# One cross-attention and mixture-of-experts stack: the second layer's expert tiles fetch and send their own rows

## The edit

`route1`, `experts1` and `combine` become one block, `ffn1`.

- Before: 48 indirect scatters of the rows to slots, then plain loads and stores by tile, then 48 indirect gathers. After: the normalised rows go to DRAM in token order, three batches during the attention and the last behind it. For every slot a source row and a target row are computed: one-hot matrices of a slot's place in its tile (ROWHOT) and of its tile (EQ, multiplied by the token's partition number and by the number of its column, COLHOT) are multiplied on PE, and VectorE decodes the sums. Tile by tile GpSimd gathers the source rows and scatters the results to a row for each (token, choice).
- The results come back with four plain loads.
- The shared network is computed for two batches ahead of the experts and for two behind them.
- W2 and half of W1 are loaded at the end of the attention, by fixed places in memory (ROOM), together with the shared weights. The tables B1 and F2B are loaded behind the one-hot products and behind the second batch of the shared network.
- The DRAM that must be zeroed shrinks from 12 pieces of 1 MB and a rest to 5.

```diff
+KBYTE = 256
+ROOM = {
+    "B1": 0, "XF": 0, "OT": 16, "ONT": 24, "QS": 30, "KS": 46, "VA": 62, "PT": 94,
+    "XN": 126, "XFT": 134, "parts": 150, "wv": 158, "wq": 160, "XNT": 162, "YG0": 166, "OSB": 174, "end": 176,
+    "rowhot": 0, "eq": 12, "routing": 16, "W2": 30, "XS": 60, "XST": 64, "W1": 66, "s1": 126,
+    "F2B": 142, "ATS": 150, "GES": 158, "YG": 66, "ATS2": 114, "GES2": 122, "ATS3": 30,
+    "colhot": 162, "HB": 162, "GE": 166, "A": 168, "AT": 170, "YS": 172,
+}
...
+        def store_rows(eng, b, stored):
+            eng.wait_ge(post.done, TPB * (b + 1))
+            ts = slice(b * TPB, (b + 1) * TPB)
+            eng.dma_start(env.xf1[:, :].rearrange("(p t) d -> p t d", t=NT)[:, ts, :], XF[:, ts, :]).then_inc(stored, 16)
...
+                if b and j == GPB1 - 1:
+                    store_rows(sp, b - 1, env.xf_stored)
+                if g == 9:
+                    ring.freed(sp, ("xn", BATCH - 1))
+                    sp.dma_start(env.s1[:, :, :], ins["s_fc1T"].rearrange("(k p) f -> p k f", p=P)).then_inc(env.s1_loaded, 16)
+            sp.wait_ge(at.s2_ready, 4 * TPB * NG)
+            for k in range(FF1 // P):
+                sp.dma_start(env.W2[:, k, :, :], ins["fc2T"].rearrange("e (k p) d -> k p e d", p=P)[k]).then_inc(env.w2_loaded, 16)
+            sp.wait_ge(at.pv_done, 2 * TPB * NG)
+            load_w1(sp, env, ins, 0)
...
+            pool.wait_ge(ring.ready, ring.number["po", BATCH - 1, 1] + 1)
+            pool.dma_start(env.s2[:, :, :], ins["s_fc2T"].rearrange("(j p) d -> p j d", p=P)).then_inc(env.s2_loaded, 16)
+            store_rows(pool, BATCH - 1, env.xf_last)
...
-            pool.wait_ge(slots_done, 1)
-            for t in range(NT):
-                for k in range(K1):
-                    pool.indirect_dma_start(
-                        out=env.xs1[:, :], out_offset=bass.IndirectOffsetOnAxis(ap=env.slot1[:, k, t:t + 1], axis=0),
-                        in_=XF[:, t, :], in_offset=None).then_inc(env.scattered, 16)
-            pool.wait_ge(env.scattered, 16 * NT * (K0 + K1))
...
+            load_w1(sp, env, ins, 1)
+            sp.wait_ge(weights_done, 1)
+            sp.wait_ge(ids_ready, 1)
+            sp.dma_start(B1[:, :, :], ins["fc1_b"].partition_broadcast(P)).then_inc(env.b1_loaded, 16)
+            sp.wait_ge(ys_ready, 2 * TPB)
+            sp.dma_start(F2B[:, :, :], ins["fc2_b"].partition_broadcast(P)).then_inc(env.f2b_loaded, 16)
+
+            for c in range(DEEP):
+                sp.wait_ge(y_stored[c], 16 * ((TILES1 - c + DEEP - 1) // DEEP))
+            sp.wait_ge(h_ready, TILES1)
+            rows = env.yk[:, :].rearrange("(p k t) d -> p k t d", k=K1, t=NT)
+            for c in range(BATCH):
+                ts = slice(c * TPB, (c + 1) * TPB)
+                sp.dma_start(YG[:, :, ts, :], rows[:, :, ts, :]).then_inc(yg_loaded[c], 16)
+            for t in range(0, NT, 2):
+                sp.wait_ge(added, K1 * (t + 2))
+                sp.dma_start(out.rearrange("(t p) d -> p t d", p=P)[:, t:t + 2, :], X[:, t:t + 2, :]).then_inc(sent, 16)
+            sp.wait_ge(sent, 16 * (NT // 2))
 
         @block.gpsimd
         def _(pool):
-            def step(r, c):
-                j = r * DEEP + c
+            pool.iota(part_no[:, :], [[0, 1]], base=0, channel_multiplier=1, allow_small_or_imprecise_dtypes=True)
+            pool.iota(tile_no[:, :, :].rearrange("p k t -> p (k t)"), [[1, K1 * NT]], base=1, channel_multiplier=0,
+                      allow_small_or_imprecise_dtypes=True).then_inc(consts, 1)
+            pool.wait_ge(env.s2_loaded, 16)
+            pool.wait_ge(env.small_loaded, 64)
+            for j in range(JS):
+                pool.tensor_scalar(s2[:, j, :], s2[:, j, :], env.smul[:, j:j + 1], None, ALU.mult).then_inc(folded, 1)
+            pool.wait_ge(consts, 1)
+            for k in range(K1):
+                pool.wait_ge(eq_done, k + 1)
+                pool.tensor_tensor(COLHOT[:, k, :, 1, :], EQ[:, k % 2, :, :],
+                                   tile_no[:, k, :].unsqueeze(2).to_broadcast([P, NT, TILES1]), ALU.mult).then_inc(hi_done, 1)
+
+            def gather(j):
+                if j >= DEEP:
+                    pool.wait_ge(xt_ready, j - DEEP + 1)
+                pool.indirect_dma_start(
+                    out=XS[:, j % DEEP, :], out_offset=None, in_=env.xf1[:, :],
+                    in_offset=bass.IndirectOffsetOnAxis(ap=source[:, j:j + 1], axis=0)).then_inc(xs_loaded[j % DEEP], 16)
+
+            def scatter(j):
                 pool.wait_ge(y_done, j + 1)
-                pool.dma_start(ys_tiles[j], YS[:, c, :]).then_inc(y_stored[c], 16)
-
-            steps(pool, step)
+                pool.indirect_dma_start(
+                    out=env.yk[:, :], out_offset=bass.IndirectOffsetOnAxis(ap=target[:, j:j + 1], axis=0),
+                    in_=YS[:, j % DEEP, :], in_offset=None, bounds_check=K1 * TOK - 1, oob_is_err=False,
+                ).then_inc(y_stored[j % DEEP], 16)
+
+            pool.wait_ge(env.xf_stored, 16 * (BATCH - 1))
+            pool.wait_ge(env.xf_last, 16)
+            pool.wait_ge(decoded, 1)
+            for j in range(TILES1):
+                gather(j)
+                if j == 0:
+                    pool.wait_ge(decoded, 2)
+                if j >= LAG:
+                    scatter(j - LAG)
+            for j in range(TILES1 - LAG, TILES1):
+                scatter(j)
             for c in range(DEEP):
                 pool.wait_ge(y_stored[c], 16 * ((TILES1 - c + DEEP - 1) // DEEP))
 
         @block.tensor
...
+            def numbers(k):
+                pe.wait_ge(rowhot_done, k + 1)
+                pe.wait_ge(lo_done, k + 1)
+                pe.wait_ge(hi_done, k + 1)
+                for t in range(NT):
+                    m = pe.matmul(ids, ROWHOT[:, k, t, :], COLHOT[:, k, t, :, :].rearrange("p a i -> p (a i)"),
+                                  start=(k == 0 and t == 0), stop=(k == K1 - 1 and t == NT - 1))
+                if k == K1 - 1:
+                    m.then_inc(ids_ready, 1)
+
+            pe.wait_ge(env.s1_loaded, 16)
+            pe.wait_ge(env.small_loaded, 64)
+            shared_in(0, range(2))
+            pe.wait_ge(run_done, 1)
+            pe.matmul(rk[:, 0:NT, :], env.before[:, :], w.all[:, :, :], start=True, stop=False)
+            pe.matmul(rk[:, 0:NT, :], env.ones[:, :], w.run[:, 0:NT, :], start=False, stop=True)
+            pe.matmul(rk[:, NT, :], env.ones[:, :], w.run[:, NT, :], start=True, stop=True).then_inc(rk_ready, 1)
+            shared_in(0, range(2, JS))
+            numbers(0)
+            shared_out(0, range(1))
+            numbers(1)
+            shared_out(0, range(1, 2))
+            numbers(2)
+            shared_out(0, range(2, TPB))
+            shared_in(1, range(JS))
+            shared_out(1, range(TPB))
+
...
+            pe.wait_ge(w2_scaled, 1)
+            pe.wait_ge(decoded, 2)
+            pe.wait_ge(shared_done, 2 * TPB)
...
+            shared_in(2, range(1))
             turn_back(r, c)
             second(r, c - 1)
+            pe.wait_ge(hb_done, TILES1)
+            shared_in(2, range(1, 2))
             second(r, c)
+            shared_in(2, range(2, JS))
+            shared_in(3, range(2))
+            pe.wait_ge(y_done, TILES1)
+            shared_out(2, range(TPB))
+            shared_in(3, range(2, JS))
+            shared_out(3, range(TPB))
 
         @block.scalar
...
+            def low(k):
+                act.wait_ge(eq_done, k + 1)
+                act.activation(COLHOT[:, k, :, 0, :], EQ[:, k % 2, :, :], ACT.Copy, scale=part_no[:, 0:1]).then_inc(lo_done, 1)
+
+            gelu(0, range(2))
+            act.wait_ge(env.w2_loaded, 16 * KF)
+            scale(range(8))
+            gelu(0, range(2, JS))
+            act.wait_ge(consts, 1)
+            low(0)
+            scale(range(8, 12))
+            low(1)
+            scale(range(12, 16))
+            low(2)
+            scale(range(16, KF * E1)).then_inc(w2_scaled, 1)
+            gelu(1, range(JS))
+
             def turn(r, c):
...
+            link(dve.tensor_copy(si[:, :, :], w.slot[:, :, :]))
+            dve.tensor_scalar(pi[:, :, :], si[:, :, :], P - 1, None, ALU.bitwise_and)
+            link(dve.tensor_scalar(qi[:, :, :], si[:, :, :], 7, None, ALU.logical_shift_right))
+            dve.tensor_copy(pf[:, :, :], pi[:, :, :])
+            link(dve.tensor_copy(qf[:, :, :], qi[:, :, :]))
+            dve.wait_ge(env.xf_stored, 16 * (BATCH - 1))
+            dve.wait_ge(env.xf_last, 16)
+            for k in range(K1):
+                if k == 2:
+                    dve.wait_ge(lo_done, 1)
+                    dve.wait_ge(hi_done, 1)
+                dve.tensor_tensor(EQ[:, k % 2, :, :], env.iota[:, 0:TILES1].unsqueeze(1).to_broadcast([P, NT, TILES1]),
+                                  qf[:, k, :].unsqueeze(2).to_broadcast([P, NT, TILES1]), ALU.is_equal).then_inc(eq_done, 1)
```

(170 more changed lines are left out.)

234 lines of the change are left out of this document (67 added, 167 removed).

## The computation

```python
logits = xt @ gate_w.T
scores = jax.nn.softmax(logits, axis=-1)
topk_w, topk_idx = jax.lax.top_k(scores, 3)
topk_w = topk_w / (jnp.sum(topk_w, axis=-1, keepdims=True) + 1e-20)
comb = jnp.zeros((T, 15)).at[jnp.arange(T)[:, None], topk_idx].add(topk_w)
h = jnp.einsum('td,efd->etf', xt, fc1_w) + fc1_b[:, None, :]       # 2 * 256 wide
a = gelu(h[..., 256:]) * h[..., :256] * geglu_mult[:, None, :]
yexp = jnp.einsum('etf,edf->etd', a, fc2_w) + fc2_b[:, None, :]
y = jnp.einsum('etd,te->td', yexp, comb)
hs = xt @ s_fc1_w.T + s_fc1_b                                      # 2 * 512 wide
ys = (gelu(hs[..., 512:]) * hs[..., :512] * s_geglu_mult) @ s_fc2_w.T + s_fc2_b
out = x + y + ys
```

## The kernel as it stood

| | us |
|---|---|
| median of three runs | 1500.29 |
| the profiled execution's own time | 1496.91 |
| its span in the profile | 1494.4 |
| TensorE (PE) busy | 1138.6 (76%) |
| VectorE (DVE) busy | 765.8 |
| ScalarE (ACT) busy | 516.2 |
| GpSimd (POOL) busy | 443.9 |
| mean granted clock of TensorE | 0.865 of 2.4 GHz |

### One profiled run, no edit

How to read it: one execution, slowest core, us unless ns; L and a number is a source line. 1 busy time by engine, 2 the same in 40 slices (tenths; PEclk the granted TensorE clock), 3 DMA queues, 4 the chain that set the end, 5 groups by cost and what they waited for, 6 DMA issues and landing times. The chain is left out here.

```text
span 1494.4 us, 20868 instructions
## 1 busy us (share of the span) xinstructions
PE 1138.6 (76%) x6676; PEld 764.5 (51%) x6677; DVE 765.8 (51%) x1557; ACT 516.2 (35%) x1080; POOL 443.9 (30%) x498
## 2 busy tenths in 40 slices
PE   5589926509999999997678889888562989999900
PEld 4234415209999999997423344434331545555500
DVE  2699386206555566543578676761600224444423
ACT  1248703105434455431226555664102112323200
POOL 3022036623322333211661541110174001111156
PEclk9779955759999999999769989998785999999955
DMA  3253013552332233301534423210664022222134
GB/s 121 77 213 152 23 37 98 152 176 77 120 90 92 73 106 119 103 19 44 169 95 108 114 44 86 44 24 1 218 248 168 0 95 81 81 81 81 60 103 133
DMA packets 87808, 146.65 MB, mean 98 GB/s; under 512 B 16730, under 2 KB 53680, under 8 KB 85942
## 3 DMA queue, kind: packets, MB, share of 16 engines
q1 hardware_dynamic: 75206, 103.75, 22.5%
q0 software_dynamic: 12528, 41.94, 8.6%
HBM read 92.33 MB, written 53.48 MB: 98 GB/s over the span
## 5 line engine op out<-in xcount | busy, mean ns | idle before, releaser
L1380 DVE TENSOR_REDUCE M<-S 128x2 f32<-128x1024 f32 x128 | 153.3, 1222 | 37.9 <-PE S L1319 34.3
L1365 ACT ACTIVATE PT<-S 128x512 f32<-128x512 f32 x256 | 138.3, 600 | 95.1 <-PE S L1343 93.7
L992 POOL TENSOR_TENSOR w12l<-stage,w12h 128x1024 fp32r<-128x1024 f32 x32 | 77.0, 2412 | 214.5 <-ACT w12h L986 214.4
L2124 PE MATMUL H<-W,XST 128*128 x248 | 122.4, 616 | 4.8 <-issue 3.8
L1168 DVE TENSOR_TENSOR HTm0l<-HFm,HTm0h 128x320 fp32r<-128x320 f32 x128 | 121.5, 949 | 1.0
L2102 POOL DMA_DIRECT2D ys<-YS x62 | 33.5, 541 | 246.8 <-DVE YS L2220 246.8
L1174 DVE TENSOR_TENSOR HFm<-Um,SGm 128x320 f32<-128x320 f32 x128 | 62.3, 487 | 80.4 <-ACT SGm L1137 80.0
L1934 PE MATMUL pg<-XFT,s 128*128 128x512 f32 x128 | 62.0, 643 | 50.7 <-DVE AT L2003 44.7
L1137 ACT ACTIVATE SGm<-Gm 128x320 f32<-128x320 f32 x128 | 56.0, 437 | 118.6 <-PE Um L1095 117.6
L1108 PE MATMUL Ym<-w3h,HTm0h 128*128 128x256 f32 x320 | 93.3, 292 | 0.0
L1108 PE MATMUL Ym<-w3l,HTm0h 128*128 128x256 f32 x320 | 90.5, 283 | 0.0
(11 more groups left out here) (287 smaller groups left out, 2465.1 us busy)
## 6 DMA issues: line engine op xcount, KB each, us to landing
stage<-in_W12T SPq DMA_DIRECT2D x32, 512.0 KB, 6.0
xs<-zeros POOLq DMA_DIRECT2D x12, 1024.0 KB, 5.5
stage<-in_W3T SPq DMA_DIRECT2D x16, 512.0 KB, 3.9
XS<-xs SPq DMA_DIRECT2D x62, 128.0 KB, 2.0
ys<-YS POOLq DMA_DIRECT2D x62, 128.0 KB, 2.0
W<-in_fc1T SPq DMA_DIRECT2D x2, 3840.0 KB
scrk<-XF SPq DMA_DIRECT2D x24, 256.0 KB
KS<-scrk SPq DMA_DIRECT2D x32, 192.0 KB
```

What stands on the lines that cost most here:

```text
L992: pool.tensor_tensor(ew.part(1, s, c), ew.stage[:, c % STAGES, :], ew.part(0, s, c).bitcast(F32), ALU.subtract).then_inc(ew.low_done, 1)
L1365: act.activation(self.PT[:, kt, 2 * j + h, :], self.S2[:, n % 3, :], ACT.Exp, scale=self.lay.scale).then_inc(self.exp_done, 1)
L1380: dve.tensor_reduce(self.M[:, g % 2, :, h, q], got, AX.X, ALU.max).then_inc(self.ring.dve_free, 1)
L2124: m = pe.matmul(H[:, c % 2, :], XST[:, c % 2, k, :], W1[:, k, bass.ds(e, 1), :], start=(k == 0), stop=(k == KD - 1))
```

## Measured

The edit saved 7.1% of the run time.

The changed kernel takes 1394.26 us (median of 8 runs, 1392.55 to 1395.01) against 1499.79 us before (median of 8, 1498.5 to 1500.62): ratio 0.9295, 95% interval 0.9285 to 0.9305. That is 7% or 105 us less.

The account below looks back on a forecast made before the run. The prediction took the kernel's end as one serial chain of routing, fetches, 62 expert tiles and gathers. From 1500.3 us it took 80 for the head and 19 for the tail: 1401 us, range 1384 to 1424.

Parts of the forecast that it names:

- head: From the logits to the first expert tile's bias addition: 163 us shrink to 80 to 83, giving back about 80 us.
- expert tiles: The 62 tiles between first bias addition and last first-layer product: 3.2 us each, no change expected.
- tail: From the last first-layer product to the end: 79 us become about 60, giving 19 us.
- part ahead of the change: Before the logits at 1057 us: shorter zero fills and earlier weight loads should be hidden, no gain.
- list decoded: In the head: slot numbers 24 us behind the logits, then one-hot products, matmuls and decoding some 18 us; 42 together.
- second batch out: In the head: the shared network's second batch adds 24 us after the decoding, out 66 us behind the logits.
- table landed: In the head: the second bias table, loaded only behind the second shared-network batch, adds 6.6 us.
- slow PE: In the head: a PE at a low clock may add 8 us.
- throughput argument: In the expert tiles: GpSimd's gather and scatter take 2.5 us a tile, under 3.2; six tiles of lag cover latency.
- the rival: In the expert tiles: gather and scatter wait for one another, 5 us a tile, kernel 1513 us; slower given 0.02.
- smaller zero fill: In the first part of the kernel: shorter zero fills should be hidden, no gain counted.
- early weight loads: In the first part of the kernel: earlier weight loads should be hidden, no gain counted.

## Afterwards

### Why the prediction was right

The forecast was 1401 us, 1384 to 1424; 1394.3 us were measured. It was a sum of a head (from the router's last logits to the first bias addition of an expert tile, -80 us), the expert tiles (0), a tail (from the last first-layer product to the end, -19) and a part ahead of the change (0). The head gained 5.6 us more than forecast and the part ahead gained 4.1, while the tiles lost 4.2, so that two of the three misses cancel in the sum.

**Main cause.** Two runs of 48 indirect transfers left the path, and half of the shared network went to where nothing else covered a fetch. The first run, scatters beneath the shared network, had PE idle for 40.6 us (1108.8 to 1149.5 us) while its products waited to be taken. With the same bytes sent as plain stores from another queue the kernel before takes 1459.4 instead of 1499.1 us, and its head is 37.7 us shorter; with half of the scatters it takes 1465.3 us. The slot list, by which each expert tile fetches and sends its own rows, gives 34.0 us in the head when all four batches of the shared network still stand ahead of the experts (129.1 us instead of 163.1). That this is less than 37.7 fits the cost of its one-hot products, which was not measured apart. The second run, gathers behind the experts, cost 40.5 us: in that same kernel the tail is 38.4 us instead of 78.9. The split then takes 51.6 us from the head and puts 21.6 into the tail, 30.0 us net (by the times, 1421.9 against 1394.3 us, it is 27.6). 34.0 + 40.5 + 30.0, less 4.2 for the tiles and with 4.1 from ahead of the change, are the 104.4 us between the two spans.

**Head, forecast -80, measured -85.6.** The forecast built the new head bottom-up, from the logits over slots, one-hot products, the second batch of the shared network and the second bias table. That is what the trace shows: list decoded 38 us after the logits (forecast 42), second batch out after 68 us (forecast 66), table landed 8.3 us behind its issue (forecast 6.6). It allowed 8 us for a slow PE, which were not needed: the second batch went in within the 14.0 us of a full clock. For the old head it only named the scatters, a table load and four batches, and overlooked that the PE work of the four batches, 97 us at a full clock, took 149 (1062.7 to 1211.8 us), mostly because of the 40.6 us of idleness. The sum was safe from this, as the old head was a measured number; the explanation was incomplete.

**Expert tiles, forecast 0, measured +4.2.** The throughput argument held: gather and scatter, 0.98 and 1.02 us and a pause of 0.3 each, fit into 3.2 us, and the rival (5 us a tile, 1513 us) did not come. Two small things were missed. First, PE waits for the second bias table and comes back at half its clock (0.50, the 1.2 GHz level). The view by stretches of the changed kernel (busy us of each engine, the granted clock behind POOL, DMA share, GB/s) shows it. The third product H takes 3.58 us instead of 1.88, and the third bias addition comes 4.41 us behind the second, where the kernel before has 2.85: 1.6 us.

```profile
core 0: us, PE busy (x) PEld busy (x) DVE busy (x) ACT busy (x) POOL busy (x), PEclk, DMA share, GB/s
1112.00:1120.00 8.00, 8.00 (x33) 5.25 (x31) 1.27 (x3) 0.00 (x0) 0.00 (x0) 1.00 0.00 0
1120.00:1126.00 6.00, 5.08 (x17) 2.30 (x16) 0.42 (x1) 0.74 (x2) 2.83 (x3) 1.00 0.72 287
1126.00:1132.00 6.00, 0.53 (x2) 0.17 (x2) 1.12 (x2) 0.68 (x2) 0.00 (x0) 0.77 0.32 109
1132.00:1136.00 4.00, 4.00 (x8) 1.94 (x9) 1.12 (x2) 0.95 (x3) 0.00 (x0) 0.50 0.00 0
```

Second, every fourth tile, where the loop turns, is about 3.64 us behind the one before instead of 3.50: 14 times 0.14, or 2 us. Kernels with a gather for each tile needed 198.8 to 200.8 us for this part, those with plain loads and stores 195.6 to 195.9.

**Tail, forecast -19, measured -18.9.** The mechanism is the one forecast: PE's two batches of the shared network set the tail, and the four loads of 7.9 us each came back beneath them. That the size agrees to 0.1 us is luck. The terms named, 48 us of shared network, four rounds of additions of 3.4 us each and a store, come to more than the 60 us that were given for them. In the trace the last product of the shared network ended 54.1 us after the last first-layer product, as the last two tiles are finished in between. The rounds followed one another every 2.7 us, and three of the last four were hidden beneath PE's work, so that only 5.9 us lay behind it.

**Ahead of the change, forecast 0, measured -4.1.** About 3 us of it fall between the third copy of the logits and the last pair of additions to X: 23.8 us before, 20.6 after. But the changed kernel without the split needs 23.8 there, and the kernel before with half of its scatters 20.6, with the same code on the engines that compute. So this is scatter between executions, not a gain of the smaller zero fill. The early weight loads were forecast to be hidden. They bring nothing, and cost 2 to 3 us: with them issued 24 us later, in the last block, the changed kernel took 1386.4 us (1382.7 to 1390.3), 8 us less. In its trace 3.0 us of the difference lie in the head, and nearly all the rest is there before the early loads are issued at all.

**The hold and the SBUF ports.** The Trainium skill, "SBUF — State Buffer", in "Who interferes with whom", has it that only VectorE and GpSimd share a port pair, that a VectorE instruction with at most one SBUF input and outside the 2-port modes does not contend with GpSimd, and that PE and ACT never wait on anyone. By that alone the scatters would have cost the shared network nothing. The traces show a cost: ScalarE took a product 43 us late, and VectorE's additions, with one input in PSUM, came up to 29 us late, while halving the run of scatters cut the hold. This does not show that a port was contended: a port lock for the 1 us of one issue would not explain it, as by the same section ScalarE has no part in the shared pair.

**What stays open.** By which path a run of indirect transfers makes the products of PE be taken late. The ends of matmuls in the trace are modelled, so it cannot tell whether PE finished late or its signal came late. Nor is it settled whether the indirect form or the length of the run decides: 48 plain stores issued by GpSimd showed no late answer while they ran, with four products ending in their last 10 us, but were over in 25.7 us.

### What to carry to other kernels

Before pricing a change by the work that it moves, look for engines that stand idle with their inputs ready; here it was 40.6 us beneath a run of indirect transfers of 60 us, and its removal is about a third of what the change brings. Indirect transfers that are paired with the tile that needs them, and take less time than the tile (here 2.6 us of 3.2), cost 4 us in 200 for 62 gathers and 62 scatters, while two runs of 48 cost about 40 us each. Work that no one waits for belongs beneath a fetch that nothing else covers: moving half of the shared network behind the experts was worth 28 us without saving an instruction.

### What the runs showed of the hardware

- Late answers in a run of indirect scatters do not start with the run. The first product that was taken late was ready 15.5 us after the first scatter in the kernel before, 18.4 us in the one with 24 scatters, and 21.6 us where 24 were put into the changed kernel, ahead of four gathers. The last late answer came 6.3, 3.2 and 3.8 us after the end of the run's last issue. The DMA engines were only 29% busy at the time (1110 to 1140 us of the kernel before).
- 24 scatters put into the changed kernel ahead of its gathers cost 9 us, 24 taken away from the 48 of the kernel before gave 34 us: the price is not per scatter.
- Weight loads of 11.5 MB can start in the block that needs them without being late: with all of them issued in the last block W2 was in and being scaled 13.5 us after its issue, and the kernel was no slower.
